# Moving half of the next item's Q/K/V projection into the attention steps, and seven more score groups into the feed-forward

**Profiler page.** The page is one execution under the profiler, slowest core; times in us unless marked ns, Lnnn a source line. Parts: engine busy times, 40 slices in busy tenths (PEclk is TensorE's granted clock), DMA queues, the critical chain, the costliest instruction groups (busy, mean ns, idle before and its releaser), DMA issues.

```text
span 2843.0 us, 50936 instructions
## 1 busy us (share of the span) xinstructions
PE 2677.1 (94%) x19518; PEld 1454.7 (51%) x19518; DVE 1932.7 (68%) x4272; ACT 1409.5 (50%) x2339; POOL 661.9 (23%) x1310
## 2 busy tenths in 40 slices
PE   7858999999999999999999999999999999999989
PEld 5534554555555455555545555554555555455544
DVE  3575776858677685857768586776858677685852
ACT  3374453736446373644637355462735546273541
POOL 1242130402213041221313122131312213131220
PEclk9658999999999999999999999999999999999999
DMA  4212011020201102020020202002020200202000
GB/s 131 77 60 49 20 39 45 24 64 20 64 20 36 48 24 62 22 64 20 29 54 24 60 24 64 18 27 58 24 60 24 60 18 30 60 24 60 16 16 15
DMA packets 61314, 117.62 MB, mean 41 GB/s; under 512 B 19344, under 2 KB 19344, under 8 KB 60560
## 3 DMA queue, kind: packets, MB, share of 16 engines
q1 hardware_dynamic: 55392, 112.77, 14.7%
q10 hardware_dynamic: 5680, 1.60, 0.3%
HBM read 46.69 MB, written 16.78 MB: 22 GB/s over the span
## 4 chain that ended last, share of the span: by engine, by line
PE 65%; DVE 24%; issue 5%; ACT 3%; POOL 2%; ACTq 1%; SPq 0%; DMA 0%; DVEq 0%; POOLq 0%
PE dense L771 19%; PE dense L735 17%; PE dense L785 11%; DVE pt_lo L982 7%; DVE score L1090 6%; PE trans L687 2%; PE dense L798 2%; PE score L832 2%; PE trans L668 2%; PE value L854 2%; PE trans L798 2%; PE trans L771 1%; DVE st L1001 1%; ACT probs L547 1%; DVE ctx_rows L1104 1%
## 5 line engine op out<-in xcount | busy, mean ns | idle before, releaser
L785 PE MATMUL dense<-w_hi,g_all 128*128 128x512 f16 x2048 | 653.6, 379 | 2.5 <-DVE out_sb L1122 2.5
L557 ACT ACTIVATE probs<-trans,small 128x512 f32<-128x512 f32 (+1 forms) x704 | 517.7, 738 | 262.0 <-PE trans L687 187.4
L982 DVE TENSOR_TENSOR pt_lo<-probs,pt_hi 128x512 f16<-128x512 f32 (+1 forms) x704 | 495.5, 707 | 175.2 <-ACT pt_hi L512 100.6
L447 POOL TENSOR_SCALAR_AFFINE_SELECT probs<-probs 128x128 f32<-128x128 f32 (+2 forms) x704 | 301.0, 430 | 881.7 <-ACT probs L557 880.4
L547 ACT ACTIVATE probs<-dense,b,small 128x512 f32<-128x512 f32 x240 | 186.5, 777 | 522.5 <-PE dense L771 522.5
L512 ACT ACTIVATE pt_hi<-probs 128x512 f16<-128x512 f32 (+1 forms) x704 | 409.2, 581 | 23.3 <-POOL probs L447 22.1
L785 PE MATMUL dense<-w_lo,g_all 128*128 128x512 f16 x1024 | 387.7, 379 | 0.0
L771 PE MATMUL dense<-h_hi,w_hi 128*128 128x512 f16 x960 | 364.8, 380 | 1.4 <-DVE h_lo L969 1.4
L771 PE MATMUL dense<-h_lo,w_hi 128*128 128x512 f16 x960 | 364.6, 380 | 0.0
L771 PE MATMUL dense<-h_hi,w_lo 128*128 128x512 f16 x960 | 364.5, 380 | 0.0
L1090 DVE CUSTOM_DVE_ANT_0 score<-score,mask_wide 128x512 f32<-128x512 f32 (+1 forms) x512 | 316.6, 629 | 5.3 <-PE score L826 5.2
(11 more groups left out here) (176 smaller groups left out, 4467.4 us busy)
## 6 DMA issues: line engine op xcount, KB each, us to landing
stacks<-g_all SPq DMA_DIRECT2D x384, 128.0 KB, 2.4
xn<-in_x SPq DMA_DIRECT2D x64, 256.0 KB, 2.7
out<-out_sb SPq DMA_DIRECT2D x64, 256.0 KB, 2.1
base<-in_x SPq DMA_DIRECT2D x60, 256.0 KB, 2.8
g_all<-in_L_cond_W SPq DMA_DIRECT2D x4, 2048.0 KB, 8.3
stacks<-max_rows SPq DMA_DIRECT2D x128, 4.0 KB, 1.7
base<-in_x ACTq DMA_DIRECT2D x2, 512.0 KB, 5.2
stacks<-in_L_cond_Wq SPq DMA_DIRECT2D x1, 1024.0 KB, 8.3
```

The source lines that it names most:

```text
L447: pool.affine_select(out=own, in_=own, compare_op=ALU.is_ge, fill=0.0, base=0, pattern=[[0, heads], [1, P]], channel_multiplier=-1).then_i ...
L557: act.activation(probs[:, g % 3, 0:width], trans_ps[g % 2][:, 0:width], ACT.Exp, bias=log_p, scale=exp_scale).then_inc(exp_done, 1)
L785: mm = pe.matmul(ff_ps[:], gsrc[:, j, t * P:(t + 1) * P], wsrc[:, j], start=(n == 0), stop=(n == F_MMS - 1))
L982: dve.tensor_tensor(pt_lo[:, g % 2, 0:width], probs[:, g % 3, 0:width], pt_hi[:, g % 3, 0:width], ALU.subtract).then_inc(p_low, 1)
```

**Old kernel.**

| what | before |
|---|---|
| median of 3 runs (lowest to highest) | 2848.01 us (2844.95 to 2848.34) |
| the profiled execution: time, span | 2844.71 us, 2843.0 us |
| granted TensorE clock, mean | 0.974 |
| PE busy, share of the span | 2677.1 us, 94% |
| DVE (VectorE) busy | 1932.7 us, 68% |
| ACT (ScalarE) busy | 1409.5 us, 50% |
| chain that ended last | PE 65%, DVE 24%, issue 5%, ACT 3%, POOL 2% |

**Reference program.**

```python
h = layernorm(x, gamma1, beta1)
Q = (h @ Wq + bq).reshape(B, T, N_HEADS, D_HEAD).transpose(0, 2, 1, 3)   # K, V alike
scores = jnp.einsum('bhqd,bhkd->bhqk', Q, K) / np.sqrt(D_HEAD)
scores = jnp.where(causal, scores, -jnp.inf)
attn = jax.nn.softmax(scores, axis=-1)
ctx = jnp.einsum('bhqk,bhkd->bhqd', attn, V)
x1 = x + ctx @ Wo + bo
h2 = layernorm(x1, gamma2, beta2)
ff = jax.nn.gelu(h2 @ W1 + b1, approximate=False) @ W2 + b2
x2 = x1 + ff
out = x + g * (x2 - x)          # g = gate_score[:, None, None]
```

**Change tried.** Units 0 to 5 (Q whole, K's first two tiles) of item i + 1 are computed as extra fillers, three matmuls a step, in steps 22 to 45 of item i's attention; `project` keeps units 6 to 11. They are written to the first 256 columns of the tiles of `g_all`, so the DMA copies to `stacks` read pieces of 256 columns instead of 512. The tail steps of the item before (turn of the last context tile, its output projection, its normalisation) move behind units 6, 7, 8 to 10. `feed_1` now holds 26 score groups instead of 19, the attention steps 18 instead of 25; the quota of the other fillers is shifted by one here and there. For the first item nothing is interleaved: its six units for item 1 follow its attention.

```diff
-FEED_AT = {0: S(0), 1: S(1, 2), 2: S(3), 3: S(4), 4: S(5), 5: S(6) + [("G", 0)], 6: S(7), 7: S(8, 9), 8: S(10), 9: S(11),
-           10: S(12, 13), 11: S(14), 12: [("G", 1)] + S(15), 13: S(16), 14: S(17, 18)}
+FEED_AT = {0: S(0), 1: S(1, 2), 2: S(3, 4), 3: S(5), 4: [("G", 0)] + S(6), 5: S(7, 8), 6: S(9), 7: S(10, 11), 8: S(12),
+           9: S(13), 10: [("G", 1)] + S(14, 15), 11: S(16, 17), 12: S(18, 19, 20), 13: S(21), 14: S(22, 23, 24), 15: S(25)}
 FEED_USES = [u for j in sorted(FEED_AT) for u in FEED_AT[j]]
-STEP_USES = {s: S(20 + s) for s in range(5, 24)}
-STEP_USES.update({1: S(19), 2: S(20, 21), 3: S(22), 4: S(23, 24), 25: [("G", 3)]})
-STEP_USES[9].append(("G", 2))
+STEP_USES = {s: S(25 + s) for s in range(1, 19)}
+STEP_USES[5].append(("G", 2))
+STEP_USES[20] = [("G", 3)]
...
-TAIL_CTX, TAIL_W, TAIL_ROWS, TAIL_H2 = 1, 3, 4, 7
+TAIL_CTX, TAIL_W, TAIL_ROWS, TAIL_H2 = 6, 7, 8, 10
...
-QUOTA = [4] * 7 + [5] * 40
+QUOTA = [4] * 7 + [5] * 4 + [6, 5] * 5 + [5] * 9 + [4] * 5 + [5] * 12
+EARLY, UNIT_MMS, UNIT_STEP, UNIT_QUOTA = 6, 3 * DK, 22, 3
...
-FILLERS = [_jobs[sum(QUOTA[:s]):sum(QUOTA[:s + 1])] for s in range(STEPS)]
+_units = [("Q", u, n) for u in range(EARLY) for n in range(UNIT_MMS)]
+FILLERS = [_units[max(0, s - UNIT_STEP) * UNIT_QUOTA:max(0, s + 1 - UNIT_STEP) * UNIT_QUOTA] +
+           _jobs[sum(QUOTA[:s]):sum(QUOTA[:s + 1])] for s in range(STEPS)]
...
-Z_TAIL_STATS, Z_TAIL_NORM = {6: 0, 8: 1}, {7: 0, 9: 1}
-Z_STATS, Z_NORM, Z_TURN = {4: 2, 9: 3}, {6: 2, 11: 3}, {0: 0, 3: 1, 8: 2, 13: 3}
+Z_TAIL_STATS, Z_TAIL_NORM = {10: 0}, {11: 0}
+Z_STATS, Z_NORM, Z_TURN = {0: 1, 4: 2, 9: 3}, {1: 1, 6: 2, 11: 3}, {0: 0, 3: 1, 8: 2, 13: 3}
...
-        qk_parts = g_all[:].rearrange("p a j t -> p (a j) t")[:, 0:4 * DK, :].rearrange(
-            "p (m s d) t -> p m s d t", m=2, s=2)
+        qk_first = g_all[:].rearrange("p a j t -> p (a j) t")[:, 0:4 * DK, :].rearrange(
+            "p (m s d) (c t) -> p m s d c t", m=2, s=2, c=2)
+        qk_later = g_all[:, :, :, 0:T // 2].rearrange("p s (m d c) t -> p m s d c t", m=2, d=DK)
...
+        def unit_ps(i, j):
+            return (score_ps if i else dense_ps)[j % 2]
...
+            def unit_mm(i, j, step):
+                m, n = j // DK, j % DK
+                ps = unit_ps(i, j)
+                if step == 0:
+                    if j == 0:
+                        pe.wait_ge(side_low, side(i - 1, ("z", TT - 1)) + 1 if i else TT)
...
+                    if j >= 2:
+                        pe.wait_ge(qkv_low, QKV * i + j - 1)
+                    elif i:
+                        pe.wait_ge(maxed, NU * i)
...
+            def project(i, first):
+                for j in range(0 if first else EARLY, QKV):
+                    for step in range(UNIT_MMS):
+                        unit_mm(i, j, step)
                     if not first:
                         tail_step(i, j)
...
                 for kind, t, n in jobs:
                     if kind == "W":
                         output(i, t, n, side_ps)
-                    elif not first:
+                    elif kind == "Q" and not first and i + 1 < B:
+                        unit_mm(i + 1, t, n)
+                    elif kind == "F" and not first:
                         feed_2(i - 1, t, n)
...
             def score_use(i, u, first):
...
                 if u == 0:
                     pe.wait_ge(stacked, 16 * STACK_DMAS * (i + 1))
+                    pe.wait_ge(qkv_low, QKV * (i + 1))
                 if NU * i + u >= 2:
                     pe.wait_ge(maxed, NU * i + u - 1)
```

More of the change, by code:

```diff
@@ L83 @@
 STEPS = NG + 3
-TAIL_CTX, TAIL_W, TAIL_ROWS, TAIL_H2 = 1, 3, 4, 7
+TAIL_CTX, TAIL_W, TAIL_ROWS, TAIL_H2 = 6, 7, 8, 10
 F_MMS, W_MMS = 3 * FJ, 3 * DK
-QUOTA = [4] * 7 + [5] * 40
+QUOTA = [4] * 7 + [5] * 4 + [6, 5] * 5 + [5] * 9 + [4] * 5 + [5] * 12
 assert sum(QUOTA) == TT * F_MMS + (TT - 1) * W_MMS and len(QUOTA) == STEPS
-CTX_EVAC = {5: (0, 0), 6: (0, 1), 7: (0, 2), 11: (1, 0), 14: (1, 1), 16: (1, 2), 22: (2, 0), 28: (2, 1), 32: (2, 2),
+EARLY, UNIT_MMS, UNIT_STEP, UNIT_QUOTA = 6, 3 * DK, 22, 3
+CTX_EVAC = {5: (0, 0), 6: (0, 1), 7: (0, 2), 11: (1, 0), 14: (1, 1), 16: (1, 2), 22: (2, 0), 28: (2, 1), 31: (2, 2),
             38: (3, 0), 44: (3, 1), STEPS: (3, 2)}
 assert all(s >= PART_LAST[part] + 4 for s, part in CTX_EVAC.items())
-CTX_AT = {0: 9, 1: 18, 2: 33}
+CTX_AT = {0: 9, 1: 18, 2: 32}
 _jobs = [(kind, t, n) for t in range(TT) for kind, count in (("F", F_MMS), ("W", W_MMS if t < TT - 1 else 0))
          for n in range(count)]
-FILLERS = [_jobs[sum(QUOTA[:s]):sum(QUOTA[:s + 1])] for s in range(STEPS)]
+_units = [("Q", u, n) for u in range(EARLY) for n in range(UNIT_MMS)]
+FILLERS = [_units[max(0, s - UNIT_STEP) * UNIT_QUOTA:max(0, s + 1 - UNIT_STEP) * UNIT_QUOTA] +
+           _jobs[sum(QUOTA[:s]):sum(QUOTA[:s + 1])] for s in range(STEPS)]
+assert sum(map(len, FILLERS)) == len(_units) + len(_jobs) and not STEP_USES.get(UNIT_STEP)
 def step_of(kind, t):
@@ L111 @@
 W_EVAC = {step_of("W", t) + 1: t for t in range(TT - 1)}
+UNIT_EVAC = {step_of("Q", u) + 1: u for u in range(EARLY)}
 W_DONE = [sum(e < s for e in W_EVAC) for s in range(STEPS)]
 _W_STEPS = [s for s in range(STEPS) if any(x[0] == "W" for x in FILLERS[s])]
-NORMS = {("h2", 0): (16, 18, 20), ("h2", 1): (28, 30, 31), ("h2", 2): (40, 42, 44)}
-Z_TAIL_STATS, Z_TAIL_NORM = {6: 0, 8: 1}, {7: 0, 9: 1}
-Z_STATS, Z_NORM, Z_TURN = {4: 2, 9: 3}, {6: 2, 11: 3}, {0: 0, 3: 1, 8: 2, 13: 3}
+NORMS = {("h2", 0): (16, 18, 20), ("h2", 1): (27, 28, 30), ("h2", 2): (40, 42, 44)}
+Z_TAIL_STATS, Z_TAIL_NORM = {10: 0}, {11: 0}
+Z_STATS, Z_NORM, Z_TURN = {0: 1, 4: 2, 9: 3}, {1: 1, 6: 2, 11: 3}, {0: 0, 3: 1, 8: 2, 13: 3}
 ROW_ORDER = [("z", t) for t in range(TT)] + list(NORMS)
@@ L290, in hidden_bank, with qk_parts, halves, heads_of @@
             return trans_ps[1] if j == FJ - 1 else dense_ps[j % 2]
+        def qk_parts(i):
+            return qk_later if i else qk_first
+        def unit_ps(i, j):
+            return (score_ps if i else dense_ps)[j % 2]
+        def halves(ps):
+            return ps[:].rearrange("p (c t) -> p c t", c=2)
+        def heads_of(ps):
+            return ps[:].rearrange("p (h d) -> p h d", h=NH)
         def value_part(i, qt, part):
@@ L304, in _, with stack_parts @@
         def _(sp):
[L305 to L309, removed]
-                        sp.wait_ge(bo_filled, 1)
[L311 to L315, removed]
+            def stack_parts(i, m):
+                if i == 0:
+                    sp.wait_ge(low_split, SPLITS if m else 2 * DK)
+                    if m == 1:
+                        sp.wait_ge(bo_filled, 1)
+                elif m == 0:
+                    sp.wait_ge(p_filled, NG * i)
+                sp.wait_ge(qkv_low, QKV * i + DK * (m + 1))
+                for part, kind in enumerate(((0, 0, 1), (0, 1, 0))[m]):
+                    for j in range(HPT):
+                        sp.dma_start(stacks[DH * part:DH * (part + 1), m, j].rearrange("p d (c t) -> p d c t", c=2),
+                                     qk_parts(i)[DH * j:DH * (j + 1), m, kind]).then_inc(stacked, 16)
             def load_x(i, t):
@@ L361, in iteration @@
             def iteration(i):
-                stack_parts(i)
+                stack_parts(i, 0)
+                if i > 1:
+                    rows_out(i - 1, TT - 1)
+                stack_parts(i, 1)
                 steps(i)
-                rows_out(i, TT - 1)
             for tile, v in ((bet1, beta1), (gam1, gamma1)):
@@ L373, in _ @@
             sp.dma_start(w1_stage[:, DK // 2:], w1_rows[:, DK // 2:]).then_inc(w1_in[1], 16)
-            stack_parts(0, True)
+            stack_parts(0, 0)
+            stack_parts(0, 1)
             for t in range(2):
@@ L382, in _ @@
                 iteration(i)
+            rows_out(B - 1, TT - 1)
             for t in range(TT):
@@ L465, in attention @@
                 split_max(i, 0)
-                for t in range(TT - 2, TT):
-                    inverse_std(n + t + 1, 0)
+                inverse_std(n + TT - 1, 0)
                 split_max(i, 1)
+                inverse_std(n + TT, 0)
                 for s in range(STEPS):
@@ L516, in high_of, with unit_high @@
                 act.activation(dst[:, :, n * P:(n + 1) * P], ps[:].rearrange("p (k t) -> p k t", k=DK), ACT.Copy).then_inc(side_high, 1)
-            def project(i, first):
[L519 to L527, removed]
+            def unit_high(i, j):
+                m, n = j // DK, j % DK
+                act.wait_ge(qkv_filled, QKV * i + j + 1)
+                if m < 2:
+                    act.activation(qk_parts(i)[:, m, 0, n], halves(unit_ps(i, j)), ACT.Identity,
+                                   bias=bs_qk[:, m, n:n + 1]).then_inc(qkv_high, 1)
+                else:
+                    act.activation(v_hi[:, n], heads_of(unit_ps(i, j)), ACT.Copy).then_inc(qkv_high, 1)
+            def project(i, first):
+                for j in range(0 if first else EARLY, QKV):
+                    unit_high(i, j)
```

(49 more changed lines are left out.)

**Estimate beforehand.** TensorE, busy 94% of the span, was taken to bound all three stages. Losing 7 and gaining 2.5 us made +4.5 us an item, +67 us over 15 items: 2848 + 67 = 2915 us, 2908 us allowing for overlap; range 2858 to 2942 us.

**After the run.** Slower: a run takes 5.3% more time than it did.

| what | after |
|---|---|
| median of 4 runs (lowest to highest) | 3005.21 us (2967.96 to 3005.41) |
| before, 4 runs beside them | 2846.48 us (2843.58 to 2848.34) |
| ratio to before | 1.0526, 95% interval 1.0445 to 1.0607 |
| profiled execution: time, span | 3005.41 us, 3003.7 us |
| granted TensorE clock, mean | 0.952 |

The change makes the kernel 5.3% slower, far beyond the predicted range of 2858 to 2942 us. Three executions took 3005 us at a mean clock of 0.952, one took 2968 us at 0.964.

What follows compares the result with a forecast made beforehand.

Steps and rivals of the forecast that it cites:

- moving projection units is neutral in itself: Projection to attention: six units, 15.6 us an item, cost TensorE the same 2.6 us each wherever they stand.
- attention gains about 2.5 us an item from seven groups fewer: Attention's first and middle windows: about 5 us less VectorE work cuts TensorE's idle time, gaining 2.5 us an item.
- the third use in a tile waits for GELU, two splits and a read, 2.4 us or more: `feed_1`, tiles 10, 12, 14: third use waits for VectorE's read, 2.7 us less 0.35 us covered, a 2.4 us stall.
- the sum of the loss in `feed_1`, put at 7 us an item: `feed_1`: three stalls make about 8 us an item, taken as 7 us because some overlap with existing bank waits.
- The forecast's 4.5 us an item: Whole item: 7 us lost in `feed_1` less 2.5 us gained in attention; over 15 items +67 us.
- its step from 8 to 7 us an item: `feed_1`: three stalls of about 8 us cut to 7 us for overlap with short bank waits already there.
- The strongest way to the other side: `feed_1`: VectorE runs ahead, stalls about 1 us an item, attention gives 3.5 us; 2810 us; faster by over 0.2%: chance 0.13.

**Why the prediction was right about the waits and wrong about their price.**

**The main cause.** With seven more score groups in `feed_1`, three of its hidden tiles carry three uses of the two score banks, and the third use needs the bank of the first, which VectorE has not read yet. TensorE waits 2.4 to 3.1 us at each third use, and behind nearly each such wait its clock falls to half for most of the next tile. With the new placing of the score groups alone, the kernel before took 3006.38 us, as slow as the whole change (3005.21 us; the kernel before took 2846.48 us beside it). With the changed kernel's same 26 groups dealt out at most two a tile, it took 2843.17 us.

**That moving projection units is neutral in itself: right.** With units moved and the score groups placed as before, the kernel took 2840.11 us against 2845.59 us.

**That attention gains about 2.5 us an item from seven groups fewer: right.** The part of an item's period outside `feed_1` fell from 116.3 to 113.5 us in the changed kernel, and to about 113.3 us with the new placing alone; with the units moved but the groups placed as before it was 115.8 us.

**That the third use in a tile waits for GELU, two splits and a read, 2.4 us or more: right.** The changed kernel shows 26 waits of 2.5 us at most and 14 of 3.1 us at most from 400 to 2800 us, 102.6 us in all, or 2.6 us each and 7.7 us for the three of an item. The forecast put the three at 7 to 8 us.

**What failed is the sum of the loss in `feed_1`, put at 7 us an item and measured at 14.0 us.** It was made of the three waits alone, and two terms were missing:

- The clock. The sum priced a wait as its own length only. Behind it, matmuls started 0.43 us apart instead of 0.22, and dense tiles took 4.28, 4.06 and 3.95 us instead of 2.59. With unused matmuls filling the waits and nothing else changed, `feed_1` fell from 64.0 to 59.2 us: 4.8 us an item, and 3005.21 - 2936.01 = 69 us of the kernel's 159 us. The slow instructions add up to the same: 1.69 + 1.47 + 1.36 us for the three dense tiles, and 0.16 us for each of the two third groups that took 0.50 us instead of 0.34, are 4.8 us. This is the term that took the time out of the range of 2858 to 2942 us: with it removed, the kernel took 2936.01 us.
- The seven groups themselves. The forecast let them leave attention and did not put them on the bill of `feed_1`: with the waits dealt away, `feed_1` still took 52.9 us instead of 50.0, 2.9 us an item, of which 7 x 0.16 = 1.1 us are the groups' own matmuls. The rest goes with short waits for VectorE in front of the late tiles, but was not measured by itself.

What is left is what the three long waits cost beyond those short ones, 59.2 - 52.9 = 6.3 us an item. So an item's 11.2 us (166.3 to 177.5 us) are 4.8 us of the clock, 6.3 us of the waits and 2.9 us of the groups, less 2.8 us outside `feed_1`. The last three alone would make 6.4 us an item, 6.4 x 15 = 96 us; the kernel that kept the waits and held the clock lost 90 us. The forecast's 4.5 us an item made 67 us, and it took 7 us off that for waits that overlap, which its step from 8 to 7 us an item had already allowed for.

**The strongest way to the other side, a VectorE that runs ahead and makes the waits short, did not come.** In VectorE's program the read of the first score group stands behind the split of the GELU of the tile just ended, and in the chain the read starts only when both splits and the row statistics are done (splits from 1196.26 us, statistics from 1197.54 us, read from 1198.28 us). With the program in this order it can't run ahead of that tile: it was busy 2.56 us of the 3.50 us around the wait.

**One wait was not seen.** The last projection unit stands in a score bank now, so the first score group of `feed_1` waits 1.6 us for it (14 waits, 22.7 us from 400 to 2800 us). The clock stays at 1.00 behind it. Its price alone was not tried; the kernel with units moved and the groups placed as before has the same wait and is no slower than the kernel before.

**What to carry to other kernels.**

When work is dealt out over the steps of a software pipeline, count the uses of each ring of buffers within one step, not only the sum over the stage: with two uses a step of the two banks the score groups of the late tiles waited 0.3 us at most here, and with three the third one waited until the consumer had finished all that its program puts before the read (2.6 us). Where TensorE is the bound, price a wait as the wait plus what its clock may lose behind it: here three waits of 2.6 us an item brought 4.8 us more. Filling the wait with any matmuls separates the two by experiment.

**What the runs showed of the hardware that was not expected.**

The clock does not follow the length of the wait alone. The 1.6 us waits ahead of `feed_1`, and the bank waits of up to 1.4 us in the kernel before, left the clock at 1.00. TensorE's longest such waits before, from 400 to 2660 us:

```profile
PE score L826 <- DVE rmax L1090: 29.3, 42, 1.4
```

Waits of 2.4 to 3.1 us lowered it nearly always: in the profiled execution of the changed kernel 42 of the 45 third uses have a stretch at half clock behind them. One that has not is at tile 14 of the `feed_1` that starts at 2582.9 us, windows of the wait and of the tile behind it:

```profile
2637.20:2639.80 2.60, 0.31 (x2) 0.00 (x0) 1.73 (x5) 0.78 (x1) 0.00 (x0) 1.00 0.00 0
2639.80:2643.00 3.20, 3.10 (x15) 1.48 (x16) 1.09 (x5) 0.14 (x1) 0.00 (x0) 1.00 0.00 0
```

TensorE works 0.31 of 2.60 us, and the clock stays at 1.00 behind it (the dense tile there took 2.59 us), where a wait of the same length at the same tile of other items brought a tile of 3.95 us. The other two are tiles 10 and 14 of the next `feed_1`. What sets these three apart was not settled. It fits that one of four executions of the changed kernel took 2967.96 us at a mean clock of 0.964 and the others 3005 us at 0.952: by the same program, fewer of its waits seem to have cost the clock. The trace of that execution was not kept, so this is argued, not shown. The four runs of the kernel whose waits are filled lie within 3 us.
